# A 64-channel attention and convolution kernel: channel 0's first half and channel 1's projections placed in the pair loading stage, with a written-out order of the first steps

### Which function is being tuned?

```python
q = (msa @ Wq + bq).reshape(B, N, L, H, Hd)      # N = 64, L = 256, H = 8, Hd = 32; k and v alike
scores = jnp.einsum('bnihd,bnjhd->bnhij', q, k) / jnp.sqrt(jnp.float32(Hd))
pb = jnp.transpose(pair @ Wpb + bpb, (0, 3, 1, 2))       # pair is 256 x 256 x 128
attn = jax.nn.softmax(scores + pb[:, None], axis=-1)
attn_out = jnp.einsum('bnhij,bnjhd->bnihd', attn, v).reshape(B, N, L, D) @ Wo + bo
x = layer_norm(msa + attn_out) * gamma + beta
for each of three layers:
    k = jnp.einsum('ijk,imk->ijmk', hx, hy)[0]           # hx, hy: the sine networks' filters
    y = causal 2-d convolution of x with k, by channel   # written with FFTs
    x = y + x * bias[:, None, None]
```

### Which lines change?

Channel 0's scores are made without STACK: `split_qk` puts its q and k parts into `TXS` and `TYS`, the tiles of the convolution's filters, and `half_scores` multiplies them by 32 partitions at a time, four products for each block of 128 rows. The block b = 0 of all eight heads (score, maximum, exponential, reciprocal, normalising) stands between pair chunks 18 to 25; b = 1 stays behind the load. Channel 0's projections move ahead to chunk 9, channel 1's q, k and values stand between chunks 13 and 17; XT of channels 1 and 2 is loaded and split during the load. STACK(0) is gone, and STACK(1) is issued behind the last chunk. The third sine argument comes after the splitting of the weights. The first steps (0 to 3) of the four compute engines are written out as lists (`first_steps`) in an order that differs from that of `step`. Filler products in the drain become 8 of 128 columns instead of 4 of 256. The loop over channels 4 to 63 keeps its order. The diff, cut to its core:

```diff
+        def split_qk(n, part):
+            if is_first(n):
+                return TXS[:, part, :, :] if part < 3 else TYS[:, 0, :, :]
+            return QKS[:, part, :, :]
...
         def stack(eng, k, c):
-            wait(eng, s_done, 8 * (k - 1) + (2 * c + 2))
+            if starts(k, 2):
+                eng.wait_ge(s_done, 8 * (k - 1) + (2 * c + 2))
             eng.wait_ge(qks_step, 4 * k + 4)
...
             for chunk in range(BUFFERS + 4, CHUNKS):
                 next_pair(chunk)
-            stack(sp, 0, 0)
-            stack(sp, 0, 1)
-            sp.wait_ge(xts_ready, 2)
-            load_xt(1)
-            stack(sp, 0, 2)
-            stack(sp, 0, 3)
+                if chunk in (13, 23):
+                    n = 1 + (chunk - 13) // 10
+                    sp.wait_ge(xts_ready, 2 * n)
+                    load_xt(n)
+            for c in range(4):
+                stack(sp, 1, c)
...
+            def half_scores(h, b, signal):
+                rows = slice(32 * (h // 2), 32 * (h // 2) + 32)
+                products = ((0, 2), (1, 2), (0, 3), (1, 3))
+                for i, (q_part, k_part) in enumerate(products):
+                    last = nc.tensor.matmul(S_bank[h % 2][:, b * L:(b + 1) * L],
+                                            split_qk(0, q_part)[rows, h % 2, b * P:(b + 1) * P],
+                                            split_qk(0, k_part)[rows, h % 2, :],
+                                            start=(i == 0), stop=(i == len(products) - 1))
+                last.then_inc(signal, 1)
+            def first_half(h):
+                if h == 0:
+                    pe.wait_ge(qks_step, 4)
+                    pe.wait_ge(filt_step, 1 + 3 * 9 + LAYERS)
+                wait(pe, max_done, h - 1)
+                half_scores(h, 0, s_half)
...
             def conv(m, layer, side):
...
-                    keep_busy(4 if m == N - 2 else 0 if layer + side == 0 else 5 if side else 7)
+                    if m == N - 2:
+                        keep_busy(8, P)
+                    else:
+                        keep_busy(0 if layer + side == 0 else 5 if side else 7)
...
-            pair_chunks(7, 12)
-            filter_layer(3)
-            pair_chunks(12, 18)
-            pe.wait_ge(xts_ready, 2)
-            pe.wait_ge(ws_ready, 2)
-            project_T(C_bank[0], 0, q_done)
-            project_T(A_bank[0], 1, k_done)
-            pair_chunks(18, 19)
-            values(0)
-            pair_chunks(19, CHUNKS)
+            pair_chunks(7, 9)
+            pe.wait_ge(xts_ready, 2)
+            pe.wait_ge(ws_ready, 2)
+            project_T(C_bank[0], 0, q_done)
+            project_T(A_bank[0], 1, k_done)
+            pair_chunks(9, 12)
+            filter_layer(3)
+            pair_chunks(12, 13)
             values(0)
+            pair_chunks(13, 16)
+            next_q(1)
+            next_k(1)
+            pair_chunks(16, 17)
+            values(1)
+            pair_chunks(17, 18)
+            for h in range(H):
+                first_half(h)
+                pair_chunks(18 + h, 19 + h)
+            pair_chunks(18 + H, CHUNKS)
             turn_bias(CHUNKS - 1)
+            def first_steps():
+                scores(0, 0)
...
-            over_channels(pe, step, 0, 3)
+            over_channels(pe, first_steps, step, 0, 3)
...
+            for h in range(H):
+                pair_chunks(18 + h, 19 + h)
+                exps(0, h, (0,))
+            pair_chunks(18 + H, CHUNKS)
...
+            for h in range(H):
+                maxima(0, h, (0,))
+                if h:
+                    first_inverse(h - 1)
+            first_inverse(H - 1)
...
+            for n in range(3):
+                split_xt_high(n)
+                split_xt_low(n)
+                if n == 1:
+                    for h in range(H):
+                        normalise(0, h, (0,))
```

More of the change, by code:

```diff
@@ L181, in is_last, with starts, is_first, over_channels @@
             return isinstance(channel, int) and channel == N - 1
-        def begins(channel, first):
+        def starts(channel, first):
             return exists(channel) and not (isinstance(channel, int) and channel < first)
-        def over_channels(eng, step, ahead, behind):
-            for n in range(-ahead, behind + 1):
-                step(n)
+        def is_first(channel):
+            return isinstance(channel, int) and channel == 0
+        def over_channels(eng, first_steps, step, ahead, behind):
+            first_steps()
             with eng.Fori(behind + 1, N - ahead) as n:
@@ L334, in step @@
             def step(n):
-                if begins(n - 4, 1):
+                if starts(n - 4, 1):
                     next_toeplitz(n - 4, 0)
-                if begins(n - 1, 2):
+                if starts(n - 1, 3):
                     next_xt(n - 1)
-                if begins(n - 2, 1):
+                if starts(n - 2, 2):
                     next_stack(n - 2, 0)
-                if begins(n - 2, 1):
+                if starts(n - 2, 2):
                     next_stack(n - 2, 1)
-                if begins(n - 2, 1):
+                if starts(n - 2, 2):
                     next_stack(n - 2, 2)
-                if begins(n - 4, 1):
+                if starts(n - 4, 1):
                     next_toeplitz(n - 4, 1)
-                if begins(n - 2, 1):
+                if starts(n - 2, 2):
                     next_stack(n - 2, 3)
-                if begins(n - 3, 1):
+                if starts(n - 3, 1):
                     next_x(n - 3)
-                if begins(n - 4, 1):
+                if starts(n - 4, 1):
                     next_toeplitz(n - 4, 2)
                 store(n - 5)
-            over_channels(sp, step, -1, 5)
+            def first_steps():
+                for n in range(1, 6):
+                    step(n)
+            over_channels(sp, first_steps, step, -1, 5)
             sp.wait_ge(out_stored, 16 * N)
@@ L418, in scores @@
                     return
+                if is_first(n):
+                    pe.wait_ge(max_done, 8 + max(h - 1, 0))
+                    half_scores(h, 1, s_done)
+                    return
                 if h % 2 == 0:
-                    pe.wait_ge(stack_loaded[h // 2], 64 * n + 64)
-                if isinstance(n, int) and n == 0 and h == 0:
-                    pe.wait_ge(filt_step, 1 + 3 * 9 + LAYERS)
+                    pe.wait_ge(stack_loaded[h // 2], 64 * n)
+                if isinstance(n, int) and n == 1 and h == 0:
+                    pe.wait_ge(max_done, 8 + (H - 1))
                 wait(pe, max_done, 16 * n + (2 * h - 2))
@@ L492, in next_k, with keep_busy @@
                 project_T(A_bank[0], 1, k_done)
-            def keep_busy(products):
+            def keep_busy(products, columns=D):
                 for _ in range(products):
-                    nc.tensor.matmul(S_bank[0][:, 0:D], WS[:, 0, 0, 0, 0:P], WS[:, 1, 0, 0, :], start=True, stop=True)
+                    nc.tensor.matmul(S_bank[0][:, 0:columns], WS[:, 0, 0, 0, 0:P], WS[:, 1, 0, 0, 0:columns],
+                                     start=True, stop=True)
             def conv(m, layer, side):
@@ new lines, in _, with first_steps @@
+            pair_chunks(18 + H, CHUNKS)
+            turn_bias(CHUNKS - 1)
+            def first_steps():
+                scores(0, 0)
+                scores(0, 1)
+                scores(0, 2)
+                scores(0, 3)
+                scores(0, 4)
+                transposes(0, 0)
+                scores(0, 5)
+                transposes(0, 1)
+                scores(0, 6)
+                transposes(0, 2)
+                scores(0, 7)
+                transposes(0, 3)
+                scores(1, 0)
+                transposes(0, 4)
+                scores(1, 1)
+                transposes(0, 5)
+                scores(1, 2)
+                transposes(0, 6)
+                scores(1, 3)
+                transposes(0, 7)
+                next_q(2)
+                scores(1, 4)
+                attend(0)
+                scores(1, 5)
+                scores(1, 6)
+                transposes(1, 0)
+                next_k(2)
+                scores(1, 7)
+                transposes(1, 1)
+                project_out(0)
+                transposes(1, 2)
+                transposes(1, 3)
+                values(2)
+                transposes(1, 4)
+                transposes(1, 5)
+                transposes(1, 6)
+                transposes(1, 7)
+                scores(2, 0)
+                scores(2, 1)
+                conv(0, 0, 0)
+                attend(1)
+                scores(2, 2)
+                scores(2, 3)
+                conv(0, 0, 1)
+                scores(2, 4)
+                next_q(3)
+                scores(2, 5)
+                next_k(3)
+                transposes(2, 0)
+                transposes(2, 1)
+                scores(2, 6)
+                conv(0, 1, 0)
+                scores(2, 7)
+                project_out(1)
+                transposes(2, 2)
```

(275 more changed lines are left out.)

76 lines of the change are left out of this document (40 added, 36 removed).

### What did one profiled run look like?

How to read it: one execution, slowest core, us unless ns; L and a number is a source line. 1 busy time by engine, 2 the same in 40 slices (tenths; PEclk the granted TensorE clock), 3 DMA queues, 4 the chain that set the end, 5 groups by cost and what they waited for, 6 DMA issues and landing times.

```text
span 1415.3 us, 47950 instructions
## 1 busy us (share of the span) xinstructions
PE 1363.4 (96%) x12489; PEld 1244.0 (88%) x12489; DVE 1203.0 (85%) x4316; ACT 1168.2 (83%) x3710; POOL 1126.2 (80%) x1916
## 2 busy tenths in 40 slices
PE   5868999999999999999999999999999999999997
PEld 2327999999999999999999999999999999999986
DVE  4306899999999999999999999999999999998984
ACT  2457888888898888888888888888888888888882
POOL 0006888888889888988889888988888889888982
PEclk8999999999999999999999999999999999999999
DMA  9997789888988988888988888889888888888873
GB/s 343 416 346 168 162 183 192 177 186 182 186 183 183 185 184 190 173 190 182 188 180 184 183 185 183 182 186 182 192 167 186 179 190 173 189 176 185 176 150 62
DMA packets 185910, 271.94 MB, mean 192 GB/s; under 512 B 23840, under 2 KB 124064, under 8 KB 181792
## 3 DMA queue, kind: packets, MB, share of 16 engines
q1 hardware_dynamic: 185456, 271.08, 85.5%
q10 hardware_dynamic: 432, 0.59, 0.1%
HBM read 119.99 MB, written 17.37 MB: 97 GB/s over the span
## 4 chain that ended last, share of the span: by engine, by line
PE 81%; DMA 6%; SPq 4%; POOL 2%; issue 2%; DVE 2%; ACT 1%; POOLq 0%; DVEq 0%; ACTq 0%
PE C_bank L221 17%; PE T_bank L449 14%; PE C_bank L226 10%; PE S_bank L425 8%; PE A_bank L464 8%; PE A_bank L437 6%; PE C_bank L242 5%; PE A_bank L476 5%; PE A_bank L242 5%; SPq L253 4%; DMA pair_sb<-in_pairT 3%; DMA TP<-filters_dram 2%; POOL PR L988 1%; PE T_bank L380 1%; DMA STACK<-QKS 1%
## 5 line engine op out<-in xcount | busy, mean ns | idle before, releaser
L988 POOL TENSOR_SCALAR PR<-PR,inv_sum 128x256 f32<-128x256 f32 x1024 | 512.0, 517 | 55.4 <-DVE inv_sum L839 51.5
L647 ACT ACTIVATE PR<-PR,neg_max 128x256 f32<-128x256 f32 x1024 | 511.2, 505 | 16.1 <-DVE neg_max L830 11.9
L830 DVE CUSTOM_DVE_ANT_0 PR<-S_bank,PB 128x256 f32<-128x256 f32 x1024 | 381.0, 418 | 80.3 <-PE S_bank L425 74.7
L449 PE MATMUL T_bank<-ident_sb,PR 128*128 128x128 f32 x2048 | 268.0, 273 | 4.9 <-POOL PR L988 2.4
L221 PE MATMUL C_bank<-TXS,XS 128*128 128x256 f32 x1134 | 257.4, 316 | 6.3 <-POOL TXS L970 3.0
L221 PE MATMUL C_bank<-TYS,US 128*128 128x256 f32 x1134 | 250.0, 310 | 1.4 <-ACT U L695 1.1
L449 PEld LDWEIGHTS T_bank<-ident_sb,PR 128*128 128x128 f32 x2048 | 228.0, 140 | 9.0 <-POOL PR L988 7.1
L661 ACT COPY PT<-T_bank 128x512 f32<-128x512 f32 x384 | 213.3, 590 | 23.1 <-PE T_bank L449 22.9
L425 PE MATMUL S_bank<-STACK 128*128 128x256 f32 x1024 | 193.1, 300 | 5.1 <-DMA STACK<-QKS 4.0
L647 ACT ACTIVATION_READ_ACCUMULATOR PR<-PR,neg_max 128x1 f32 x1024 | 197.6, 193 | 0.0
L221 PEld LDWEIGHTS C_bank<-TXS,XS 128*128 128x128 f32 x1134 | 172.7, 190 | 8.6 <-issue 7.5
(11 more groups left out here) (80 smaller groups left out, 2791.4 us busy)
## 6 DMA issues: line engine op xcount, KB each, us to landing
STACK<-QKS SPq DMA_DIRECT2D x1024, 128.0 KB, 2.4
TP<-filters_dram SPq DMA_DIRECT2D x192, 256.0 KB, 5.0
pair_sb<-in_pairT SPq DMA_DIRECT2D x32, 1024.0 KB, 8.9
XT<-in_xT SPq DMA_DIRECT2D x64, 256.0 KB, 5.3
XR<-in_x SPq DMA_DIRECT2D x64, 256.0 KB, 4.6
out<-OUT SPq DMA_DIRECT2D x64, 256.0 KB, 4.8
W<-in_w SPq DMA_DIRECT2D x4, 256.0 KB, 9.8
filters_dram<-taps ACTq DMA_DIRECT2D x3, 192.0 KB, 9.6
```

What stands on the lines that cost most here:

```text
L449: last = nc.tensor.transpose(T_bank[h % 2][:, j * L + b * P:j * L + (b + 1) * P], PR[:, h, b, j * P:(j + 1) * P], ident_sb[:, :])
L647: nc.scalar.activation(PR[:, h, b, :], PR[:, h, b, :], ACT.Exp, bias=neg_max[:, h, b:b + 1], scale=-1.0, accum_out=row_sum[:, h, b:b + 1]) ...
L830: nc.vector.tensor_tensor_reduce(out=PR[:, h, b, :], in0=S_bank[h % 2][:, b * L:(b + 1) * L], in1=PB[:, h, b, :], scale=-1.0, scalar=3.0e3 ...
L988: nc.gpsimd.tensor_scalar(PR[:, h, b, :], PR[:, h, b, :], inv_sum[:, h, b:b + 1], 1.0, ALU.mult, ALU.mult).then_inc(norm_done, 1)
```

### How long did it take before?

| | before |
|---|---|
| time, median of 3 | 1420.3 us |
| the profiled execution | 1417.09 us, its span 1415.3 us |
| busy share of the span | TensorE 96%, VectorE 85%, ScalarE 83%, GpSimd 80% |
| granted clock of TensorE, mean | 0.99 |
| chain that ended last | TensorE 81%, DMA 6%, SyncE's queue 4% |
| pair loads | 32 of 1024 KB, 8.9 us from issue to landing |
| STACK copies | 1024 of 128 KB, 2.4 us from issue to landing |

### What was predicted before the run?

DMA bounds the load, then waits such as STACK's follow, and TensorE bounds from 160 us on. Gain 4.6 + 7 - 1 = 10.6, rounded up to 11 us: 1409 us, between 1401 and 1416.

### What happened to the run time?

Run time went down by 0.67%.

The changed kernel takes 1410.43 us (median of 7, 1406.74 to 1414.51) beside 1420.3 us: ratio 0.9933, 95% interval 0.9915 to 0.9951.

What follows compares the result with a forecast made beforehand.

Steps and rivals of the forecast that it cites:

- The load is bound by DMA and has room on TensorE: Pair tensor load, 60 to 80 us: DMA engines set the pace at share 1.01, TensorE busy 17.29 of 20 us.
- Some 7 of 9.3 idle us come back: Behind the load: some 7 of TensorE's 9.3 idle us return, as channel 0 starts without STACK and channel 1 is ready.
- TensorE's work behind the load shrinks by 4.6 us: Behind the load: 6.5 us of channel 1's projections leave, channel 0's remaining half softmax costs 1.9 us more; 4.6 us net.
- a better clock of the first products: First products behind the load: their clock was the reason to round the 10.6 us sum up to 11 us.
- Two more XT loads lengthen the load by 1 us: Load stage: two added XT loads cost an estimated 1 us at the load's rate of 408 GB/s.
- The way to the other side: Load stage: projections and half scores hold back pair products, 14 us lost, about 1423 us; slower given chance 0.05.

### Why the prediction came out right, and which of its terms were mis-sized

The forecast was 1409 us, measured were 1410.43 us, in the range of 1401 to 1416. The main cause of the gain is that TensorE waits some 6 us less behind the load. From the last pair product of the load to channel 6's q projection, which lies in the steady loop, the length and TensorE's busy time (the first two numbers behind the stretch) are these, before and after, in two pairs of traces. In the second pair the kernel before has other filler products in the drain, which made no difference (ratio 1.0013), and the changed kernel is measured again.

```profile
97.18:205.60 108.42, 98.94 (x858) 88.78 (x859) 84.09 (x331) 88.06 (x286) 79.80 (x138) 0.95 0.81 175
100.46:201.80 101.34, 98.52 (x838) 87.79 (x839) 79.44 (x311) 82.35 (x265) 72.16 (x126) 0.93 0.73 160
96.44:203.80 107.36, 98.92 (x858) 88.91 (x859) 84.44 (x331) 88.06 (x286) 79.51 (x137) 0.95 0.81 176
98.03:198.55 100.52, 97.44 (x838) 86.36 (x839) 79.72 (x311) 82.33 (x265) 72.48 (x126) 0.95 0.74 160
```

The stretch is shorter by 7.0 us in the mean (107.9 to 100.9). Idle time fell from 9.48 to 2.82 us and from 8.44 to 3.08, by 6.0 us in the mean; TensorE's work shrank by only 0.4 and 1.5 us. The largest of the waits that went is that for STACK (2.1 us in the second pair), which channel 0 no longer needs:

```profile
PE S_bank L425 <- DMA STACK<-QKS: 3.1, 2, 2.4
```

Most of the others were for normalising and for copies of transposed rows. Without STACK channel 0 needs four products for one, and there is a gain only because the load stage takes half of them. With that half of channel 0's softmax put back behind the load and all else left as changed, the kernel took 1419.0 us, level with the one before (ratio 1.0013, 0.9995 to 1.0032): the waits stayed gone, but 32 products more took 8.7 us. With channel 1's projections put back the kernel took 1414.95 us, and with the old order of the first steps 1412.22 us, beside 1410.43 and 1410.86 us in two comparisons of the changed kernel. Over the same stretch the three put-backs cost 8.2, 5.0 and 2.7 us. They don't add up to the gain, since each was tried in the new frame: the kernel before never paid for channel 0's four products. No run put STACK back for channel 0 by itself, so what its wait alone was worth is read from the trace and not shown by an experiment.

Point by point:

- *The load is bound by DMA and has room on TensorE.* It held in the main. From 60 to 80 us TensorE is busy for 19.30 us where it was 17.29, at a DMA share of 1.02, and its waits for pair chunks fell from 20.2 to 13.9 us over the load (21.8 to 12.6 in the second pair), before and after:

```profile
PE T_bank L380 <- DMA pair_sb<-in_pairT: 20.2, 18, 2.9
PE T_bank L395 <- DMA pair_sb<-in_pairT: 13.9, 14, 2.7
```

- *Some 7 of 9.3 idle us come back.* It held: TensorE's idle time from 100 to 160 us fell from 9.30 to 3.15 us, by 6.2 us; in the second pair of traces from 8.31 to 2.79, by 5.5 us.

- *TensorE's work behind the load shrinks by 4.6 us: 6.5 us of channel 1's projections leave, and four products for one cost 1.9 us more in the half that stays, at 0.48 us for four.* This is the term that was mis-sized: the work shrank by 0.4 and 1.5 us. The projections were about as large as said: the products of q, k and v in the stretch took 6.3 us less in the first pair of traces and 5.0 in the second. But channel 0's products took 7.30 us where those over STACK had taken 4.30 (7.21 and 4.29 in the second pair), so 3.0 us more and not 1.9:

```profile
98.00:113.10 15.10, 4.30 (x16) 3.22 (x16) 0.66 0.98 221
100.00:125.00 25.00, 7.30 (x32) 5.72 (x32) 0.73 0.55 132
```

  The 0.48 us was a duration of the steady loop, at the full clock and with products over 128 partitions. Four half-score products took 0.66 us at the full clock and 1.15 us from 108 to 112 us, at the low one. The forecast valued the projections taken away at the low clock (2.56 us each) and the products left behind at the full one, though they now stand in that very stretch. And it put at nothing the transposes, of which there are as many as before; more of them now stand at the low clock, at 1.04 us for one head where two heads took 0.87 us in the steady loop. All 160 of them, before and after (22.69 and 24.99 us in the second pair):

```profile
97.18:205.60 108.42, 22.25 (x160) 17.56 (x160) 0.95 0.81 175
100.46:201.80 101.34, 26.11 (x160) 20.17 (x160) 0.93 0.73 160
```

  The forecast had rounded up for a better clock of the first products; the mean clock from 100 to 160 us fell from 0.93 to 0.89 (0.94 to 0.91 in the second pair).

- *Two more XT loads lengthen the load by 1 us.* It was more: the last pair product started 3.3 us later in the first pair of traces and 1.6 us later in the second. Why is open. In the first trace of the changed kernel the pair products never wait for a chunk from 42.6 to 75.6 us, where those before waited for each from 49.6 to 60.4 us, so TensorE might have held the loads back for a while. Yet the DMA share stays near 1 there and only the rate is lower, 374 GB/s from 50 to 60 us where it was 421; in the second trace of the changed kernel it is 415 GB/s. And the moved work taken back out of the load didn't bring the last pair product forward: it started at 99.77 us without the half softmax and at 98.95 us without channel 1's projections, while the XT loads stayed.

- *The way to the other side* was that work waited for in order would hold back the pair products by 14 us. The last pair product came 3.3 and 1.6 us later for all reasons together, so it cost at most 3.3 us.

The terms behind the load thus came to 7 us (6.0 of waits and 1.0 of work) and not to the 11.6 of the forecast (7 and 4.6), and with the longer load channel 6 stood 3.8 and 5.3 us earlier in the two pairs of traces. Something that the forecast didn't have made up for it: from channel 6 to the end, where the change alters only the drain's fillers, the two traces of the old pipeline take 1209.7 and 1209.6 us and the two of the changed kernel 1206.8 and 1206.6. The four kernels made from the changed one by an edit, with the same loop, take 1206.9 to 1208.7 us, so these 3 us are not a fixed gain. The fillers of the drain aren't it: alone they made no difference (1.0013). Part of it is waiting in the loop, as the stretch from 200 to 1320 us shows, before:

```profile
200.00:1320.00 1120.00, 1117.68 (x10505) 1055.99 (x10504) 1028.88 (x3745) 989.73 (x3187) 987.55 (x1676) 1.00 0.87 183
```

and after:

```profile
200.00:1320.00 1120.00, 1119.67 (x10516) 1056.83 (x10520) 1029.82 (x3746) 991.63 (x3190) 987.41 (x1680) 1.00 0.87 183
```

The second column is TensorE's busy time: 2.3 us idle before and 0.3 after, in the other pair 3.3 and 1.0. The waits are few and lie at other places in each trace, most of them for GpSimd's split of a convolution tile. Why the loop waits less after another start is open; no experiment was made on it. So the mechanism was rightly named but over-sized by some 5 us in its stretch, and about 3 us came from elsewhere. The traces of the two pairs differ by 6.7 and 8.3 us in all; the first comparison's 9.9 us stands beside 5.1 us (0.36% of 1417 us) in the second, whose interval (0.9948 to 0.9980) the forecast 11 us lie outside. That the total came within 1.5 us of the measured one is thus in part luck. The starting value is another part of it: the 1420.3 us from which the 11 us were taken are over 3 us above the 1416.72 and 1417.07 us that the same kernel took in larger samples on two chips, from which the same sum would have given 1406 us.

### What carries over to other kernels?

A stage bound by loads has room for later work, but work that is cheap there is dear behind it: the same four products took 0.66 us under the load and 1.15 us in the busy stretch that followed at the low clock. Price what stays behind by the clock of the stretch in which it will stand, not by that of the steady loop. And compare start-ups by anchors in the trace (last load, a step of the steady loop): here they showed parts of 3 to 8 us that times with a scatter of 4 us would hardly have told apart.

### What was not expected of the hardware?

In each of the eight traces TensorE's clock went to the lower of its two levels, 1.2 of 2.4 GHz, between 0.3 and 14 us after the start of the last pair product, and stayed there for some 7 to 24 us in all. In the changed kernel it went down between 104 and 108 us and was back at 1.00 by 120 us, through a stretch in which TensorE was busy without a pause:

```profile
96.00:100.00 4.00, 1.65 (x12) 0.58 (x12) 0.00 (x0) 0.96 (x2) 0.00 (x0) 1.00 1.04 242
100.00:104.00 4.00, 3.32 (x24) 2.00 (x24) 0.16 (x1) 1.35 (x3) 0.00 (x0) 1.00 1.07 247
104.00:108.00 4.00, 3.60 (x19) 2.71 (x17) 2.34 (x14) 2.18 (x8) 1.09 (x3) 0.69 1.08 234
108.00:112.00 4.00, 4.00 (x17) 3.22 (x16) 1.58 (x7) 1.68 (x5) 0.80 (x2) 0.50 0.88 226
...
120.00:124.00 4.00, 4.00 (x51) 2.93 (x50) 3.02 (x17) 3.78 (x15) 2.54 (x6) 1.00 0.00 0
```

With filler products put between the last six pair chunks TensorE was busy for 16.92 of the 18 us before the fall, at the full clock, and the clock still stood at 0.50 from 108 to 112 us:

```profile
90.00:108.00 18.00, 16.92 (x128) 11.71 (x127) 2.51 (x14) 7.80 (x21) 1.46 (x4) 1.00 1.00 305
108.00:112.00 4.00, 4.00 (x17) 2.89 (x15) 1.69 (x7) 1.97 (x7) 1.36 (x3) 0.50 0.83 160
```

The Trainium skill, page "TensorE: Matmul & The Clock Gate", Part 1, says that "the default state is throttled, and activity releases the throttle"; the rise to 1.00 in the busy stretch agrees with it, the fall behind those 18 us does not follow from it, and what brought it on is open. From 103 us to the fall TensorE did half-score products over 32 partitions and transposes; no run put other products in that place, so whether the kind of product matters was not tested.
